# A graph network on one core: the three layers written out, banks that swap per layer, bias rows placed under the statistics, and two weight units per layer subtracted on GpSimd

## The chip, the core and the metric

The kernel runs on one core of one Trainium2 chip. The core has TensorE (PE; its weight loads are listed apart as PEld), VectorE (DVE), ScalarE (ACT), GpSimd (POOL) and SyncE (SP, which issues the DMAs here). The metric is the device time of one execution in microseconds. The time of a kernel is the median of its runs.

## What is computed

Four graph blocks over 128 nodes with 768 features each, one after the other, each followed by a layer norm. The change lies in the first block, which has three layers. `src` and `dst` are 2176 edges.

```python
nodes = node_features @ Wn.T + bn
edge_proj = edge_features @ We.T + be
for l in range(L):                               # L = 3
    msgs = nodes[src] + nodes[dst] + edge_proj
    agg = jax.ops.segment_sum(msgs, dst, num_segments=n)
    combined = jnp.concatenate([nodes, agg], axis=-1)
    h = combined @ W1[l].T + b1[l]               # 1536 in, 768 out
    h = _layernorm(h, ln_g[l], ln_b[l])
    h = jax.nn.relu(h)
    h = h @ W2[l].T + b2[l]                      # 768 in, 768 out
    nodes = h + nodes
qkv = nodes @ Wqkv.T + bqkv                      # then attention, and three more blocks
```

## The kernel before

Every engine has a program of its own, written by hand in a fixed order. The engines meet at semaphores only, and an engine never passes an instruction that waits.

**Split products.** A layer's weights, W1 and W2, are nine units of 128 x 1536 numbers. SyncE loads unit j into the lower half of a ring (line 240). ScalarE casts it to a rounded "high" part in the ring's upper half (`high_part`, L908). The "low" part is the unit less its high part. VectorE subtracts it in place (`low_part`, L1143: ring and highs in, lows out). Activations are split in the same way. A product of x and w is then three products: high x by high w (L595), high x by low w (L597), low x by high w (L602). Units 0 to 5 are W1 (0 to 2 the first half of its 768 outputs, 3 to 5 the second), and 6 to 8 are W2. PE waits for the low part of a unit at its first use (`layer_unit`).

**One layer.** The *front* (`fronts`, L562 and L566) transposes each half of `nodes` into T and multiplies it with the mixing matrix into G, which gives the aggregate. ACT and DVE make high and low parts of both. *W1* (`split_products`): per half 24 products with high inputs (12 chunks, two products each), 12 with low inputs, and a bias row (`add_row`, L412), into A[0] and A[1]. *Norm:* DVE's two `bn_stats` (L1243), aggregate, variance, GpSimd's power -1/2 (L379); DVE and ACT normalise; PE transposes six chunks (L630), three into T[0] and three into T[1]; ACT applies gain, shift and ReLU to the first three, once for the high part and once in full (L954), DVE to the others (L1261, L1265); DVE makes the low parts (L1268, L1271). Ten products with zeros (`keep_warm`, L403) keep PE at work meanwhile. *W2* (L595 to L602 again): per half 12 high products, 6 low ones and a bias row into A[2] and A[3]. *End:* DVE adds each half to `nodes` (L1279), and the next front begins.

**DVE's order at the end of a layer** is: low parts of the chunks, unit 8, unit 0 of the next layer, first half of `nodes`, unit 1 of the next layer, second half of `nodes`. Unit 2 of the next layer comes after its aggregate.

**Loads.** SyncE reloads units 0 to 2 once the first half of W1 is done with its bias row (`layer_read`), 3 to 5 after the second, 6 to 8 after the halves of W2.

**Loops.** Each engine runs the three layers as a hardware loop (PE runs layer 0 apart). Gains and shifts of a layer are first copied to `lncol`, as a loop can't name their columns.

Of the kernel before, what the change touches and what calls it, by code (L numbers as in the profile page):

```python
# [13 lines left out]
P = 128  # L14
# [38 lines left out]


# [52 lines left out]
def gnn_kernel(nc, x_in, src_in, dst_in, edge_in, stream_in, cols_in, rows_in, blk_in, blka_in, att_in, out):  # L107
    ctx = ExitStack()
    with ctx:
# [29 lines left out]
        lncol = sb("lncol", [P, 2 * KC])  # L139
# [92 lines left out]

        scratch = nc.dram_tensor("row_parts", [3, sum(ROW_LEN)], BF16).ap()
# [4 lines left out]
        def _(sp):  # L238
# [49 lines left out]
            def layer_read(l, j):  # L288

                sp.wait_ge(sem("hidden_proj" if j < 6 else "update_proj"),  # L290
                           2 * l + 1 + (j // 3 if j < 6 else int(j > 6)))
                sp.nop(nofuse=True)
                sp.wait_ge(sem(f"weights{j}_in"), 16 * l + (32 if j < PRELUDE else 16))
                sp.nop(nofuse=True)


            with sp.Fori(0, LAYERS - 1) as l:
# [15 lines left out]
            load_vectors("c2")  # L313
            for u in range(U_C1, U_C2):
# [3 lines left out]
            for u in range(U_V, U_V + 3):  # L318
                layer_read(LAYERS - 1, u % REGION)
                load(unit_index(u), place(u), u % REGION)  # L320
            for u in range(U_C2, U_C2 + 3):
                follow(u)
# [36 lines left out]
        def _(pool):  # L359
# [21 lines left out]
            pool.wait_ge(sem("edge_sums"), 1)  # L381
            pool.memset(w_l, 0.0).then_inc(sem("w_zero"), 1)
            pool.memset(w_r, 0.0).then_inc(sem("w_zero"), 1)

            pool.wait_ge(sem("w_zero"), 2)
            pool.wait_ge(sem("wlr"), 1)
            for i, w in enumerate((w_l, w_r)):
                for q in range(2):
                    s = slice(q * O1, (q + 1) * O1)
                    pool.tensor_copy(w[s, q:H1:2, :],  # L390
                                     wlr[s, i * H1 + q:(i + 1) * H1:2].unsqueeze(2).broadcast_to([O1, H1 // 2, P])
                                     ).then_inc(sem("w_lr"), 1)
                    pool.wait_ge(sem("w_lr"), 2 * i + q + 1)
            for n in range(LAYERS + 6):
# [4 lines left out]
        def _(pe):  # L399
# [45 lines left out]
            def layer_unit(l, j):  # L445

                pe.wait_ge(sem("weight_low"), REGION * l + (j + 1))
# [107 lines left out]
            def fronts(l):  # L555

                for half in range(2):
# [6 lines left out]
                    for c in range(HC):  # L564
                        cc = half * HC + c
                        mm = pe.matmul(G[half][:, c * P:(c + 1) * P], nodes[:, cc * P:(cc + 1) * P], mixT[:, :],  # L566
                                       start=True, stop=True)
# [20 lines left out]
            def split_products(l, bank_, b0, xs, bias, done):  # L588

                for k, (high, _, ready, _) in enumerate(xs):  # L590
                    b = b0 + k * HALF
                    ready()
                    if b % UNIT == 0 or k == 0:
                        layer_unit(l, b // UNIT)
                    pe.matmul(bank_[:, 0:HALF], high, highs_r[:, b:b + HALF],  # L595
                              start=(k == 0), stop=False)
                    pe.matmul(bank_[:, 0:HALF], high, lows_r[:, b:b + HALF],  # L597
                              start=False, stop=False)
                for k, (_, low, _, ready) in enumerate(xs):
                    b = b0 + k * HALF  # L600
                    ready()
                    pe.matmul(bank_[:, 0:HALF], low, highs_r[:, b:b + HALF],  # L602
                              start=False, stop=False)
                add_row(bank_, *bias).then_inc(sem(done), 1)
# [8 lines left out]
            def layer(l):  # L613
# [6 lines left out]
                for half in range(2):  # L620
                    split_products(l, A[half], half * 2 * KC * HALF, xs, ("b1", l * D + half * HALF, HALF),
                                   "hidden_proj")
                keep_warm(A[2], W_NORM)

                for c in range(KC):
                    if c < 2:
                        pe.wait_ge(sem("hidden_norm_a"), 2 * l + (c + 1))
                    if c == HC:
                        pe.wait_ge(sem("hidden_norm_b"), l + 1)
                    pe.transpose(T[c // HC][:, (c % HC) * P:(c % HC + 1) * P], norm[:, c * P:(c + 1) * P],  # L630
                                 ident[:, :]).then_inc(sem("hidT_psum"), 1)

                xs = [(hid_high[:, k, :], hid_low[:, k, :],
                       after(("hid_high_a", HC * l + (k + 1)) if k < HC else ("hid_high_b", l + 1)),
                       after(("hid_low", 2 * l + (1 + k // HC)))) for k in range(KC)]
# [5 lines left out]
            with pe.Fori(1, LAYERS) as l:  # L641
# [253 lines left out]
        def _(act):  # L895
# [7 lines left out]
            def high_part(l, j):  # L903

                act.wait_ge(sem(f"weights{j}_in"), 16 * l + (32 if j < PRELUDE else 16))
                act.nop(nofuse=True)
# [20 lines left out]
            def layer(l):  # L927
# [15 lines left out]
                act.nop(nofuse=True)  # L943
                high_part(l + 1, 0)

                act.wait_ge(sem("ln_shift"), l + 1)
                act.activation(norm[:, HALF:D], A[1][:, 0:HALF], ACT.Identity, bias=mrs[:, 0:1],
                               scale=rstd[:, 0:1]).then_inc(sem("hidden_norm_b"), 1)

                act.wait_ge(sem("lncol"), 2 * l + 2)  # L950
                act.wait_ge(sem("hidT_psum"), KC * l + HC)
                for dst, done in ((hid_high, "hid_high_a"), (hidT, "hid_full")):
                    for c in range(HC):
                        act.activation(dst[:, c, :], T[0][:, c * P:(c + 1) * P], ACT.Relu,  # L954
                                       bias=lncol[:, KC + c:KC + c + 1], scale=lncol[:, c:c + 1]
                                       ).then_inc(sem(done), 1)
                for j in (1, 2):
                    high_part(l + 1, j)

            with act.Fori(0, LAYERS) as l:  # L960
                layer(l)
# [146 lines left out]
        def _(v):  # L1108
# [110 lines left out]
            def layer(l):  # L1219

                v.tensor_copy(lncol[:, 0:KC], cols[:, bass.ds(l * KC + COL_LNG, KC)]).then_inc(sem("lncol"), 1)
                v.tensor_copy(lncol[:, KC:2 * KC], cols[:, bass.ds(l * KC + COL_LNB, KC)]).then_inc(sem("lncol"), 1)

# [406 lines left out]
```

## Time and profile before

| what | value |
|---|---|
| median of 3 runs | 267.04 us (266.99 to 269.33) |
| the profiled execution | 269.54 us, of which the span of the profile is 267.8 |
| mean granted TensorE clock | 0.97 |
| PE / DVE / ACT / POOL busy, share of the span | 92% / 79% / 46% / 6% |
| layer 1 (59.60 to 86.56 us) | 26.96 us |

All times inside the execution come from the profiled one and count from its span's start. The 1.74 us that lie around the span belong to the execution's time, too. A matmul's duration overlaps that of the next, so the distance between starts is what one costs. An engine's idle time counts only where another waits for it. A granted clock of 1.00 is 2.4 GHz, 0.50 is 1.2 GHz.

### The profile page before, as it was taken

The page shows a single profiled execution, that of the slowest core. Times are in us where ns is not written, and L with a number is a line of the kernel's source. Part 1 is how long each engine was busy: PE and PEld are TensorE (multiplying, and loading weights), DVE is VectorE, ACT ScalarE, POOL GpSimd, SP SyncE. Part 2 cuts the span into 40 slices and gives each one's busy share as a digit, 9 for nine tenths or more (in the row PEclk, how much of TensorE's full clock was granted, in tenths as well). Part 3 has the DMA queues.
Part 4 walks back from the last instruction along what each step waited for, and adds up shares of the span by engine and source line. Part 5 has one row for each costly group of instructions (what it writes and reads, how often), then busy time and mean ns, then how long its engine had stood idle before and what let it go on. Part 6 is the DMA issues. An engine that isn't in the chain of part 4 may idle for free.

```text
span 267.8 us, 3823 instructions
## 1 busy us (share of the span) xinstructions
PE 247.2 (92%) x1339; PEld 191.6 (72%) x1339; DVE 212.4 (79%) x449; ACT 122.1 (46%) x174; POOL 16.8 (6%) x32
## 2 busy tenths in 40 slices
PE   8997989999999999999989999999999999799970
PEld 4583979589958995886776959566664688589850
DVE  0984899698979897999999788978644338889965
ACT  3252577548754874527184113951331236448100
POOL 4004800000000000000000000000000000000000
PEclk9997799999999999999999999999999999799995
DMA  7999976876597658999949753026053009100001
GB/s 272 404 328 357 419 313 217 345 265 236 186 361 278 235 196 347 406 425 363 357 157 397 296 198 157 0 69 264 11 228 117 0 21 408 44 0 2 0 1 59
DMA packets 12571, 58.50 MB, mean 218 GB/s; under 512 B 2630, under 2 KB 3078, under 8 KB 12422
## 3 DMA queue, kind: packets, MB, share of 16 engines
q1 hardware_dynamic: 12556, 58.30, 57.4%
q8 instruction: 9, 0.15, 0.2%
q14 instruction: 6, 0.05, 0.1%
HBM read 57.82 MB, written 0.47 MB: 218 GB/s over the span
## 4 chain that ended last, share of the span: by engine, by line
PE 41%; DVE 33%; ACT 8%; issue 7%; DMA 5%; SPq 2%; POOL 2%; DVEq 1%; POOLq 0%; ACTq 0%
PE bank L430 6%; DVE lows L1143 5%; DVE highs L1341 5%; PE bank L602 5%; PE bank L595 5%; DVE nodes L1308 4%; PE bank L597 4%; DMA blka<-in_blka 4%; ACT lows L973 3%; PE bank L471 2%; POOL rstd L379 2%; DMA region<-in_rows 1%; DVE norm L1204 1%; PE bank L467 1%; PE bank L469 1%
## 5 line engine op out<-in xcount | busy, mean ns | idle before, releaser
L1143 DVE TENSOR_TENSOR lows<-ring,highs 128x1536 fp32r<-128x1536 f32 x30 | 52.5, 1787 | 0.4
L908 ACT CAST highs<-ring 128x1536 fp32r<-128x1536 f32 x30 | 42.5, 1485 | 7.3 <-DMA ring<-in_stream 7.3
L595 PE MATMUL bank<-highs,act_parts 128*128 128x384 f32 x108 | 38.1, 353 | 1.9 <-ACT act_parts L954 0.8
L597 PE MATMUL bank<-lows,act_parts 128*128 128x384 f32 x108 | 36.3, 336 | 0.0
L403 PE MATMUL bank<-warm 128*128 128x512 bf16 x115 | 30.4, 405 | 1.3 <-POOL warm L360 1.3
L973 ACT CAST lows<-ring 128x1536 fp32r<-128x1536 f32 x14 | 20.4, 1490 | 9.0 <-PE bank L471 5.1
L430 PE MATMUL bank<-ring,actT 128*128 128x384 f32 x72 | 24.5, 490 | 0.0
L595 PEld LDWEIGHTS bank<-highs,act_parts 128*128 128x128 f32 x108 | 20.3, 188 | 5.5 <-issue 2.1
L602 PE MATMUL bank<-highs,act_parts 128*128 128x384 f32 x108 | 20.7, 336 | 0.0
L403 PEld LDWEIGHTS bank<-warm 128*128 128x128 bf16 x115 | 11.1, 103 | 13.2 <-issue 3.1
L597 PEld LDWEIGHTS bank<-lows,act_parts 128*128 128x128 f32 x108 | 20.3, 188 | 0.0
L467 PE MATMUL bank<-lows,act_parts 128*128 128x384 f32 x56 | 19.6, 350 | 0.1
L430 PEld LDWEIGHTS bank<-ring,actT 128*128 128x128 f32 x72 | 13.3, 190 | 8.9 <-issue 0.8
L379 POOL TENSOR_TENSOR rstd<-veps,mhalf 128x1 f32<-128x1 f32 x9 | 5.0, 551 | 226.8 <-DVE veps L1196 157.1
L602 PEld LDWEIGHTS bank<-highs,act_parts 128*128 128x128 f32 x108 | 18.8, 188 | 0.1
L1341 DVE TENSOR_TENSOR highs<-ring,lows 128x1536 fp32r<-128x1536 f32 x10 | 17.3, 1753 | 1.1 <-ACT lows L973 1.1
L469 PE MATMUL bank<-lows,act_parts 128*128 128x384 f32 (+1 forms) x40 | 14.1, 353 | 0.0
L469 PE MATMUL bank<-highs,act_parts 128*128 128x384 f32 x40 | 13.4, 336 | 0.0
L1036 ACT COPY h_nat<-bank 128x384 f32<-128x384 f32 (+1 forms) x8 | 4.1, 513 | 18.2 <-PE bank L430 10.5
L1308 DVE CUSTOM_DVE_ANT_0 nodes<-ring,pair 128x384 f32<-128x384 f32 x24 | 11.9, 555 | 0.1
L832 PEld LDWEIGHTS bank<-actT,ring 128*128 128x128 f32 x96 | 11.3, 193 | 0.7 <-issue 0.5
L1308 DVE CUSTOM_DVE_ANT_0 nodes<-ring,att_c 128x384 f32<-128x384 f32 x24 | 11.8, 554 | 0.0
(228 smaller groups left out, 441.1 us busy)
## 6 DMA issues: line engine op xcount, KB each, us to landing
ring<-in_stream SPq DMA_DIRECT2D x65, 768.0 KB, 6.9
ring<-in_edge SPq DMA_DIRECT2D x2, 768.0 KB, 8.6
region<-in_att SPq DMA_DIRECT2D x1, 1024.0 KB, 4.5
att_c<-in_att SPq DMA_DIRECT2D x1, 768.0 KB, 15.8
pair<-in_att SPq DMA_DIRECT2D x1, 768.0 KB, 8.9
region<-in_att SPq DMA_DIRECT2D x1, 768.0 KB, 6.3
ring<-in_edge SPq DMA_DIRECT2D x1, 640.0 KB, 11.1
x<-in_x SPq DMA_DIRECT2D x1, 384.0 KB, 3.0
```

What stands on the lines that cost most here:

```text
L403: pe.matmul(bank_[:, :], warm[:, 0:P], warm[:, :], start=True, stop=True)
L430: mm = pe.matmul(bank_[:, 0:w], lhsT[:, k, :], ring[:, o:o + w], start=(k == 0), stop=(stop and k == chunks - 1))
L467: pe.matmul(bank_[:, 0:w], high[:, k, :], rounded(wh, w), start=(k == 0 and not after_rows), stop=False)
L469: mm = pe.matmul(bank_[:, 0:w], high[:, k, :], rounded(wl, w), start=False, stop=False)
L595: pe.matmul(bank_[:, 0:HALF], high, highs_r[:, b:b + HALF], start=(k == 0), stop=False)
L597: pe.matmul(bank_[:, 0:HALF], high, lows_r[:, b:b + HALF], start=False, stop=False)
L602: pe.matmul(bank_[:, 0:HALF], low, highs_r[:, b:b + HALF], start=False, stop=False)
L908: act.copy(highs_r[:, u], ring[:, u]).then_inc(sem("weight_high"), 1)
L973: act.copy(rounded(high_place(u), UNIT), ring[:, place(u):place(u) + UNIT]).then_inc(sem("late_high"), 1)
L1143: v.tensor_tensor(lows_r[:, u], ring[:, u], highs_r[:, u].bitcast(F32), ALU.subtract).then_inc(sem("weight_low"), 1)
L1308: v.tensor_tensor_reduce(junk_of_two(), ring[:, at:at + HALF], att[name][:, i * D + half * HALF:i * D + (half + 1) * HALF], 1.0, 0.0, ALU. ...
L1341: v.tensor_tensor(rounded(place(u), UNIT), ring[:, place(u):place(u) + UNIT], rounded(high_place(u), UNIT).bitcast(F32), ALU.subtract).the ...
```

## The change

- The loops over the layers are written out on all engines, and `lncol` is gone: gains and shifts are read from `cols`. A few `nop`s go.
- Even layers have the W1 result in A[0:2] and the aggregate in G, odd layers the other way round (`hidden_banks`, `spare_banks`).
- Bias rows open their banks instead of closing them. b2 of this layer and b1 of the next are written after W1, in place of five (three in the last layer) of the ten `keep_warm` products.
- `split_products` becomes `high_products` and `low_products`. For W2, both halves' high products come before both halves' low products. Loads wait for the high products alone (`hidden_read`, `update_read`).
- The six transposed chunks no longer share two banks by threes: chunk 0 and chunk 1 go to the free ends of the spare banks, 2 and 3 to T[0], 4 and 5 to T[1]. ACT takes four chunks and begins with chunk 0 as soon as it is there; DVE takes two.
- GpSimd subtracts units 2 and 8 of each layer (`subtract_high`), DVE the other seven. GpSimd's fills and copies for a later block (L382 to L390) move from before layer 0 into its end.
- DVE's low parts of unit 0 and unit 1 of the next layer both stand ahead of the halves of `nodes`. ACT casts unit 1 of the next layer before the norm, unit 2 after it.

```diff
+POOL_SLOTS = (2, REGION - 1)
+VECTOR_SLOTS = [j for j in range(REGION) if j not in POOL_SLOTS]
+A_CHUNKS = 4
...
+        hidden_banks = [A[0:2] if l % 2 == 0 else G for l in range(LAYERS)]
+        spare_banks = [G if l % 2 == 0 else A[0:2] for l in range(LAYERS)]
+        chunk_bank = [[s[0][:, HALF:HALF + P], s[1][:, HALF:HALF + P], T[0][:, 0:P], T[0][:, P:2 * P],
+                       T[1][:, 0:P], T[1][:, P:2 * P]] for s in spare_banks]
...
-                sp.wait_ge(sem("hidden_proj" if j < 6 else "update_proj"),
+                sp.wait_ge(sem("hidden_read" if j < 6 else "update_read"),
                            2 * l + 1 + (j // 3 if j < 6 else int(j > 6)))
...
+            def subtract_high(l, j):
+                u = slice(j * UNIT, (j + 1) * UNIT)
+                pool.wait_ge(sem("weight_high"), REGION * l + (j + 1))
+                pool.tensor_tensor(lows_r[:, u], ring[:, u], highs_r[:, u].bitcast(F32), ALU.subtract
+                                   ).then_inc(sem("pool_low"), 1)
+
+            subtract_high(0, 2)
+            for l in range(LAYERS):
+                reciprocal_deviation(l)
+                subtract_high(l, REGION - 1)
+                subtract_high(l + 1, 2)
...
                 for half in range(2):
-                    split_products(l, A[half], half * 2 * KC * HALF, xs, ("b1", l * D + half * HALF, HALF),
-                                   "hidden_proj")
-                keep_warm(A[2], W_NORM)
+                    b0 = half * 2 * KC * HALF
+                    high_products(l, hidden_banks[l][half], b0, xs).then_inc(sem("hidden_read"), 1)
+                    low_products(hidden_banks[l][half], b0, xs).then_inc(sem("hidden_proj"), 1)
+                first_rows(A[2:4], "b2", l * D, HALF, stop=True)
+                if l + 1 < LAYERS:
+                    first_rows(spare_banks[l], "b1", (l + 1) * D, HALF, stop=True)
+                keep_warm(T[0], W_NORM - (5 if l + 1 < LAYERS else 3))
...
-                for half in range(2):
-                    split_products(l, A[2 + half], (2 * 2 * KC + half * KC) * HALF, xs,
-                                   ("b2", l * D + half * HALF, HALF), "update_proj")
+                for half in range(2):
+                    high_products(l, A[2 + half], (2 * 2 * KC + half * KC) * HALF, xs).then_inc(sem("update_read"), 1)
+                for half in range(2):
+                    low_products(A[2 + half], (2 * 2 * KC + half * KC) * HALF, xs).then_inc(sem("update_proj"), 1)
...
-                high_part(l + 1, 0)
+                for j in range(2):
+                    high_part(l + 1, j)
...
                 for dst, done in ((hid_high, "hid_high_a"), (hidT, "hid_full")):
-                    for c in range(HC):
-                        act.activation(dst[:, c, :], T[0][:, c * P:(c + 1) * P], ACT.Relu,
+                    for c in range(A_CHUNKS):
+                        act.wait_ge(sem("hidT_psum"), KC * l + (c + 1 if c < 2 else 4))
+                        act.activation(dst[:, c, :], chunk_bank[l][c], ACT.Relu,
...
-                for j in (1, 2):
-                    high_part(l + 1, j)
+                high_part(l + 1, 2)
...
+                low_part(l + 1, 0)
+                v.wait_ge(sem("hid_full"), A_CHUNKS * (l + 1))
+                v.tensor_tensor(of(hid_low, 0, A_CHUNKS), of(hidT, 0, A_CHUNKS),
+                                of(hid_high, 0, A_CHUNKS).bitcast(F32), ALU.subtract).then_inc(sem("hid_low"), 1)
...
-                low_part(l, 8)
+                low_part(l + 1, 1)
                 for half in range(2):
-                    low_part(l + 1, half)
                     v.wait_ge(sem("update_proj"), 2 * l + (half + 1))
```

What stands where on the engines that meet at a layer's end, first VectorE, from the shift and gain of its own chunks (hidT) to the two additions to nodes. Before:

```order
L1261 TENSOR_SCALAR hidT<-bank,lncol 128x128 [waits lncol,hidT_psum]
L1261 TENSOR_SCALAR hidT<-bank,lncol 128x128 x2
L1265 TENSOR_SCALAR act_parts<-hidT 128x384 [waits vector_step]
L1268 TENSOR_TENSOR act_parts<-hidT,act_parts 128x384 [waits hid_full]
L1271 SCALAR_TENSOR_TENSOR act_parts<-hidT,act_parts 128x384 [waits hid_high_b]
L1143 TENSOR_TENSOR lows<-ring,highs 128x1536 [waits weight_high]
L1143 TENSOR_TENSOR lows<-ring,highs 128x1536 [waits weight_high]
L1279 TENSOR_TENSOR nodes<-bank,nodes 128x384 [waits update_proj]
L1143 TENSOR_TENSOR lows<-ring,highs 128x1536 [waits weight_high]
L1279 TENSOR_TENSOR nodes<-bank,nodes 128x384 [waits update_proj]
```

The same stretch of VectorE in the changed kernel (its line numbers are its own; L1188 is the subtraction of a unit, L1318 the addition to nodes):

```order
L1297 TENSOR_SCALAR hidT<-bank,cols 128x128 [waits hidT_psum]
L1297 TENSOR_SCALAR hidT<-bank,cols 128x128
L1306 TENSOR_SCALAR act_parts<-hidT 128x256 [waits vector_step]
L1188 TENSOR_TENSOR lows<-ring,highs 128x1536 [waits weight_high]
L1309 TENSOR_TENSOR act_parts<-hidT,act_parts 128x512 [waits hid_full]
L1312 SCALAR_TENSOR_TENSOR act_parts<-hidT,act_parts 128x256 [waits hid_high_b]
L1188 TENSOR_TENSOR lows<-ring,highs 128x1536 [waits weight_high]
L1318 TENSOR_TENSOR nodes<-bank,nodes 128x384 [waits update_proj] x2
```

Two subtractions stand where three stood; both are ahead of the two additions, and one has moved in ahead of the chunks' low parts.

GpSimd, from its last set-up step to the powers (rstd) of the layers. Before:

```order
L382 MEMSET region 128x1536 [waits edge_sums,rows_one]
L383 MEMSET region 128x1536
L390 COPY region<-wlr 64x6x128 [waits wlr,w_zero]
L390 COPY region<-wlr 64x6x128 [waits w_lr] x3
L379 TENSOR_TENSOR rstd<-veps,mhalf 128x1 [waits ln_var,w_lr]
L379 TENSOR_TENSOR rstd<-veps,mhalf 128x1 [waits ln_var] x8
```

In the changed kernel (L396 is the power, L402 the subtraction of a unit, L412 to L420 the fills and copies):

```order
L402 TENSOR_TENSOR lows<-ring,highs 128x1536 [waits weight_high,rows_one]
L396 TENSOR_TENSOR rstd<-veps,mhalf 128x1 [waits ln_var]
L402 TENSOR_TENSOR lows<-ring,highs 128x1536 [waits weight_high] x2
L412 MEMSET region 128x1536 [waits edge_sums]
L413 MEMSET region 128x1536
L420 COPY region<-wlr 64x6x128 [waits wlr,w_zero]
L420 COPY region<-wlr 64x6x128 [waits w_lr] x3
L396 TENSOR_TENSOR rstd<-veps,mhalf 128x1 [waits ln_var,w_lr]
L402 TENSOR_TENSOR lows<-ring,highs 128x1536 [waits weight_high] x2
```

Seven subtractions have come in, one ahead of the first power and two behind each layer's; the fills and copies stand behind those of layer 0.

## Rows read from the trace of the kernel before

**Rows 1.** Busy time by stretch, layer 1: window and length, PE, PEld, DVE, ACT, POOL, clock, DMA.
```profile
59.60:86.56 26.96, 26.38 (x147) 22.34 (x147) 23.87 (x33) 17.28 (x20) 0.55 (x1) 1.00 0.71 261
```

**Rows 2.** Order of time, layer 1, PE in W1: start, duration, engine, line, operation.
```profile
61.85 0.42 PE L595 MATMUL bank<-highs,act_parts 128*128 128x384 f32 x1
...
66.10 2.24 PE L602 MATMUL bank<-highs,act_parts 128*128 128x384 f32 x12
68.28 0.33 PE L412 MATMUL bank<-row,ones 3*128 x1
68.54 0.44 PE L595 MATMUL bank<-highs,act_parts 128*128 128x384 f32 x1
```

**Rows 3.** Order of time, layer 1, from the second statistics into W2.
```profile
75.35 0.56 DVE L1243 BATCH_NORM_STATS2 stats<-bank 128x6 f32<-128x384 f32 x1
...
76.50 0.55 POOL L379 TENSOR_TENSOR rstd<-veps,mhalf 128x1 f32<-128x1 f32 x1 [26.44 <-DVE veps L1250]
...
77.67 1.22 PE L630 MATMUL bank<-ident,norm 128*128 128x128 f32 x6
78.60 1.16 ACT L954 ACTIVATE act_parts<-bank,lncol 128x128 fp32r<-128x128 f32 x3 [0.59 <-PE bank L630]
78.93 1.05 DVE L1261 TENSOR_SCALAR hidT<-bank,lncol 128x128 f32<-128x128 f32 x3 [0.86 <-PE bank L630]
79.19 0.44 PE L595 MATMUL bank<-highs,act_parts 128*128 128x384 f32 x1 [0.30 <-ACT act_parts L954]
...
80.01 0.36 DVE L1265 TENSOR_SCALAR act_parts<-hidT 128x384 fp32r<-128x384 f32 x1
80.68 2.88 ACT L908 CAST highs<-ring 128x1536 fp32r<-128x1536 f32 x2
```

**Rows 4.** Order of time, end of layer 1 and the next front.
```profile
81.78 3.42 DVE L1143 TENSOR_TENSOR lows<-ring,highs 128x1536 fp32r<-128x1536 f32 x2
...
85.12 0.55 DVE L1279 TENSOR_TENSOR nodes<-bank,nodes 128x384 f32<-128x384 f32 x1
...
86.56 0.55 PE L562 MATMUL bank<-ident,nodes 128*128 128x128 f32 x3
...
87.25 0.55 DVE L1279 TENSOR_TENSOR nodes<-bank,nodes 128x384 f32<-128x384 f32 x1
...
88.83 0.42 PE L595 MATMUL bank<-highs,act_parts 128*128 128x384 f32 x1
```

**Rows 5.** GpSimd's copies and VectorE's subtractions at 26 to 32 us; last, L1143's min/median/max.
```profile
26.38 0.82 POOL L390 COPY region<-wlr 64x768 f32<-64x768 f32 x1
27.25 2.24 POOL L390 COPY region<-wlr 64x768 f32<-64x768 f32 x1
29.56 2.23 POOL L390 COPY region<-wlr 64x768 f32<-64x768 f32 x1
...
26.62 2.19 DVE L1143 TENSOR_TENSOR lows<-ring,highs 128x1536 fp32r<-128x1536 f32 x1
28.73 2.37 DVE L1143 TENSOR_TENSOR lows<-ring,highs 128x1536 fp32r<-128x1536 f32 x1
...
L1143 DVE TENSOR_TENSOR lows<-ring,highs x30: 1748/1751/2374, 26.6 to 114.7; 128x1536 fp32r<-128x1536 f32 x30
```

**Rows 6.** PE's longest early wait; then PE busy by stretch, clock, DMA share and GB/s.
```profile
22.11 0.40 PE L547 MATMUL bank<-blka 64*128 64x24 f32 x2 [1.49 <-DMA blka<-in_blka]
...
24.00:26.00 2.00, 2.00 (x6) 0.50 1.01 415
...
28.00:30.00 2.00, 2.00 (x12) 0.56 1.03 424
```

**Rows 7.** Order of time, layer 0: PE's wait for unit 2, units 6 and 7, statistics.
```profile
37.37 0.44 PE L595 MATMUL bank<-highs,act_parts 128*128 128x384 f32 x1 [0.61 <-DVE lows L1143]
...
44.80 3.43 DVE L1143 TENSOR_TENSOR lows<-ring,highs 128x1536 fp32r<-128x1536 f32 x2
...
48.29 0.56 DVE L1243 BATCH_NORM_STATS2 stats<-bank 128x6 f32<-128x384 f32 x1
```

More of the change, by code:

```diff
@@ L288, in layer_read @@
             def layer_read(l, j):
-                sp.wait_ge(sem("hidden_proj" if j < 6 else "update_proj"),
+                sp.wait_ge(sem("hidden_read" if j < 6 else "update_read"),
                            2 * l + 1 + (j // 3 if j < 6 else int(j > 6)))
-                sp.nop(nofuse=True)
                 sp.wait_ge(sem(f"weights{j}_in"), 16 * l + (32 if j < PRELUDE else 16))
-                sp.nop(nofuse=True)
-            with sp.Fori(0, LAYERS - 1) as l:
+            for l in range(LAYERS - 1):
                 for j in range(REGION):
@@ L565, in fronts @@
                         cc = half * HC + c
-                        mm = pe.matmul(G[half][:, c * P:(c + 1) * P], nodes[:, cc * P:(cc + 1) * P], mixT[:, :],
-                                       start=True, stop=True)
+                        mm = pe.matmul(spare_banks[l][half][:, c * P:(c + 1) * P], nodes[:, cc * P:(cc + 1) * P],
+                                       mixT[:, :], start=True, stop=True)
                     mm.then_inc(sem("agg_psum"), 1)
@@ L601, in split_products @@
                     ready()
-                    pe.matmul(bank_[:, 0:HALF], low, highs_r[:, b:b + HALF],
-                              start=False, stop=False)
-                add_row(bank_, *bias).then_inc(sem(done), 1)
+                    mm = pe.matmul(bank_[:, 0:HALF], low, highs_r[:, b:b + HALF],
+                                   start=False, stop=True, skip_group_check=True)
+                return mm
             def after(*waits):
@@ L1239, in layer @@
                     low_part(l, j)
+                hb = hidden_banks[l]
                 for half in range(2):
                     v.wait_ge(sem("hidden_proj"), 2 * l + (half + 1))
-                    step(v.bn_stats(stats[:, 6 * half:6 * half + 6], A[half][:, 0:HALF]))
+                    step(v.bn_stats(stats[:, 6 * half:6 * half + 6], hb[half][:, 0:HALF]))
                     if half == 0:
@@ L1246, in layer @@
                         low_part(l, 7)
[L1248 to L1251 removed]
+                row_stats(l)
                 v.tensor_scalar(mrs[:, :], mv[:, 0:1], rstd[:, 0:1], -1.0, ALU.mult, ALU.mult
                                 ).then_inc(sem("ln_shift"), 1)
[L1254 removed]
@@ L1255, in layer @@
-                normalise(norm[:, P:HALF], A[0][:, P:HALF]).then_inc(sem("hidden_norm_a"), 1)
+                normalise(norm[:, 0:P], hb[0][:, 0:P]).then_inc(sem("hidden_norm_a"), 1)
+                normalise(norm[:, P:HALF], hb[0][:, P:HALF]).then_inc(sem("hidden_norm_a"), 1)
                 v.wait_ge(sem("hidT_psum"), KC * l + KC)
-                v.wait_ge(sem("lncol"), 2 * l + 2)
-                for c in range(HC):
-                    cc = HC + c
-                    ins = v.tensor_scalar(hidT[:, cc, :], T[1][:, c * P:(c + 1) * P], lncol[:, cc:cc + 1],
-                                          lncol[:, KC + cc:KC + cc + 1], ALU.mult, ALU.add)
@@ L1263, in layer @@
-                step(ins)
-                full, high = hidT[:, HC:2 * HC, :].rearrange("p k n -> p (k n)"), half_of(hid_high, 1)
-                v.tensor_scalar(high, full, 0.0, None, ALU.max).then_inc(sem("hid_high_b"), 1)
-                v.wait_ge(sem("hid_full"), HC * l + HC)
-                v.tensor_tensor(half_of(hid_low, 0), half_of(hidT, 0), half_of(hid_high, 0).bitcast(F32),
-                                ALU.subtract).then_inc(sem("hid_low"), 1)
+                for c in range(A_CHUNKS, KC):
+                    ins = v.tensor_scalar(hidT[:, c, :], chunk_bank[l][c],
+                                          cols[:, COL_LNG + l * KC + c:COL_LNG + l * KC + c + 1],
+                                          cols[:, COL_LNB + l * KC + c:COL_LNB + l * KC + c + 1], ALU.mult, ALU.add)
@@ L1279, in layer @@
                     v.tensor_tensor(nh, A[2 + half][:, 0:HALF], nh, ALU.add).then_inc(sem("nodes"), 1)
-            LINKS = 4
-            at = done[0]
-            with v.Fori(0, LAYERS) as l:
-                done[0] = l * LINKS + at
+            for l in range(LAYERS):
                 layer(l)
-            done[0] = at + LAYERS * LINKS
             weighed = [0]
```

96 lines of the change are left out of this document (51 added, 45 removed).

## The prediction

> **What bounds the kernel now.** I read the busy time by stretch first. A graph layer lasts 26.96 us, and in it TensorE is busy for 26.38 us, VectorE for 23.87, ScalarE for 17.28 and GpSimd for 0.55 [rows 1]. So TensorE leads, VectorE is close behind, and GpSimd is free. Then I read the order of time in layer 1. I count from S, the start of the second statistics instruction of the layer (75.35 there), since every layer passes it.
>
> From the first W1 product (61.85) to S it is 13.50 us, and TensorE never stops: 24 high-input products to 66.10, 12 low ones to 68.28, a bias row, and the second half from 68.54 [rows 2]. One product costs about 0.175 us (4.25 us for the first 24).
>
> After S a chain of small steps runs through four engines: statistics, GpSimd's power at S+1.15, transposes from S+2.32, ScalarE's first ReLU only at S+3.25, the first W2 product at S+3.84 [rows 3].
>
> Then VectorE is the bound. It subtracts units 8 and 0 (S+6.4 to S+9.8), adds the first half of the nodes at S+9.77, subtracts unit 1 and adds the second half at S+11.90. TensorE's next front starts at S+11.21 and the next W1 product 2.27 us later [rows 4].
>
> Layer 0 has its own stall: TensorE waits for VectorE's unit 2 at 37.37, and S stands at 48.29 because VectorE's units 6 and 7 end at 48.23 [rows 7].
>
> **The change, step by step.** The sum is made on the profiled execution (269.54 us: span 267.8 and 1.74 around it). The median of the runs is 267.04, 2.5 lower, and I carry the difference over to it unchanged.
>
> *Bias rows.* A W1 half costs 36 products and a row: 68.54 - 61.85 = 6.69 us [rows 2]; without the row 36 x 0.175 = 6.30. With 0.25 for the last product to land, W1 to S takes 2 x 6.30 + 0.25 = 12.85 in place of 13.50: **-0.65 per layer** after layer 0. The four rows go under the statistics, where five warm products leave; TensorE waits there for the norm anyway (transposes at S+2.32), so they cost nothing. Were that cover too short, each would cost at most the 0.26 between 68.28 and 68.54 [rows 2].
>
> *Chunk banks apart, ACT takes four.* The first ReLU need not wait for three transposes: it starts 0.4 us after the first one, at about S+2.75, not S+3.25. TensorE's own transposes end near S+3.55, so its first W2 product moves only from S+3.84 to about S+3.65. ScalarE then has eight ReLU steps at 0.35 ([rows 3]: six from 78.60 to 80.68). The last ends at S+5.7, and the cast of unit 2 (1.44 us, half of the pair at 80.68) at about **S+7.2**. That time matters below.
>
> *All high W2 products before the low ones.* With two rows gone, TensorE's W2 work is 36 x 0.175 = 6.3 us: free of waits it would end at S+9.95.
>
> *Two units go to GpSimd.* VectorE loses 1.75 us twice per layer. What does GpSimd's subtraction cost? No row shows it. The nearest is GpSimd's copy of 768 columns: 0.82 us when undisturbed [rows 5]. Twice the columns and two inputs instead of one give 4 x 0.82 = **3.3 us**, which I take. The bounds are 1.64 (second input free) and 4.9 (the write takes its own turn, 6 x 0.82).
>
> The same rows show the price of doing it beside VectorE. The second and third copies took 2.24 and 2.23 us, and VectorE's two subtractions beside them 2.19 and 2.37, where the median of 30 is 1.751 [rows 5]. The times fit two engines that take turns whole: the first subtraction, issued at 26.62 while the first copy ran to 27.20, lost 0.44; the copy issued at 27.25 ended at 29.49, just 0.8 after that subtraction's end at 28.81; the next subtraction ended 1.75 after the copy. Whoever asks first goes next. The Trainium skill says the same (SBUF — State Buffer, Who interferes with whom): a VectorE instruction with two inputs in SBUF and a GpSimd instruction that reads SBUF exclude each other, by an exclusive lock that is held for the whole instruction. The trace agrees, by the 2.24 us of a 0.82 us copy. The skill also has a price (GPSIMD Engine Reference, Elementwise — side-by-side cycle accounting): 4497 ns for a two-input add of 2048 columns, by which I estimate 3.4 us for 1536 columns and a sum 0.3 us above mine.
>
> *Unit 8* starts after the power, at S+1.75, and ends at S+5.05. VectorE mostly reads PSUM then. Its ReLU copy, from SBUF to SBUF (0.36 us, ready at S+4.46 since two chunks replace three), may wait to S+4.95. Unit 0 follows to S+7.0, then the low part of the first four chunks (512 columns, about 0.65) to S+7.6.
>
> *Unit 2* is asked for at S+7.2, while that runs; so GpSimd is next in turn, from S+7.55 to S+10.85. Behind it wait VectorE's low part of the last two chunks (to S+11.2) and unit 1 (to S+12.85), and behind these the first half of the nodes: S+13.35. TensorE does the low products that it can until about S+9.0 and then stands for the last chunks until S+11.1. The next front starts at **S+13.3 instead of S+11.2: +2.1**, in all three layers (the third delays the query projection). Without the turn-taking it would start at S+9.95.
>
> *Front to W1.* The halves of the nodes now come 0.5 us apart, not 2.1 [rows 4], so the front has no wait inside: 2.0 us, not 2.27, **-0.25**.
>
> *Layer 0.* Unit 2 is off VectorE, so its later subtractions start earlier by 1.75 us, less what it then waits for ScalarE's casts, which come one per 1.4 us (about 0.7). S is still set by units 6 and 7: about 47.25, **-1.0**. *Query stage:* one subtraction less before its low parts, **-0.3**. Loops written out, and earlier loads after the high products, I price at nothing: ScalarE's casts are hidden under W1, and without that cover each layer would gain or lose at most one 1.44 us cast.
>
> *Clock.* TensorE would stand 2.1 us in one piece. Rows show one such case: after 1.49 us without work (up to 22.11) the granted clock was 0.50, the 1.2 GHz level, in 24 to 26, and still 0.56 on average in 28 to 30 [rows 6]. A fall after S+11 would put the rest of the low products and the front at half speed. The eight low products left (1.4 us) and the front (2.0 us) would then take up to 3.4 us more; most of the former is covered by VectorE's unit 1, and the clock may be back in the front. I take **+0.8** per layer, with 0 and 2.2 as bounds.
>
> Sum: 3 x 2.1 - 2 x (0.65 + 0.25) - 1.0 - 0.3 = +3.2 without the clock (270.2), and +5.6 with it: **272.6 us**.
>
> **Rivals.**
> - *The clock holds* (2.4 GHz throughout): 270.2. For it: a good part of TensorE's wait is cut in two (2.1 and then 0.7 us). Against it: 1.49 us was enough.
> - *GpSimd's subtraction is short*, at 1.64 us. Unit 8 disturbs nothing, unit 2 ends at S+9.0, the nodes come at S+10.7 and the front starts at S+11.2: no loss there. Sum: -1.8 - 1.3 = -3.1, 263.9. It is even at 2.5 us (front at S+12.2), above that slower. For it speaks only that a second input might be read beside the first.
> - *No turn-taking between two subtractions*: front at S+9.95, 3 x (-1.25) - 3.1 = -6.9, **260.2**, faster. Against it stand the four stretched instructions; for it, that these were copies with one, broadcast input on 64 partitions.
> - *GpSimd is slower*, 4.9 us: unit 8 ends at S+6.65, front at about S+16, 3 x 4.8 - 3.1 = +11.3, 278.3.
>
> **Chances.** Turns at about 3.3 us with the clock falling 0.38 (the forecast, 270.8 to 275), with the clock held 0.17, short 0.15, no turns 0.20, slow 0.10. 1% is 2.7 us, about what a measurement of this kernel can tell from no change. Faster by more: all of no turns and half of short, 0.27. Within 1%: the rest of short and the lower part of the held clock, 0.17. Slower: 0.56. The range 260 to 277 leaves out half of no turns and most of slow, 0.18.
>
> **What would show it.** In the changed profile GpSimd's subtractions should last 3 us or more, and longer when VectorE is in its own; VectorE's short low part of two chunks (about 0.4 us of work) should show 3 us and more, or unit 1 nearly 5. The first ReLU at S+2.75, W1 to S in 12.85, and the next front at S+13.3 are the steps; granted clock of 0.5 somewhere in the W2 stretch would confirm the last term. A front before S+11 with VectorE's subtractions all at 1.75 would make the prediction wrong; so would a cast of unit 2 that ends after S+8, since then unit 1 goes first and GpSimd waits.

## The result, and the profile of the changed kernel

The changed kernel takes 271.73 us (median of 24 runs, 269.41 to 276.28), the kernel before 267.23 us on the same chips (24 runs, 266.20 to 271.15). The ratio is 1.0142, with a 95% interval of 1.0116 to 1.0168: slower by 1.4%, or 3.1 to 4.5 us.

| what | before | after |
|---|---|---|
| profiled execution (span) | 269.54 us (267.8) | 270.79 us (269.0) |
| PE / DVE / ACT / POOL busy | 92 / 79 / 46 / 6% | 91 / 78 / 46 / 14% |
| first W1 product of layer 0 | 32.99 | 30.57 |
| S of the three layers | 48.29, 75.35, 102.33 | 43.58, 72.69, 100.92 |
| first W1 product to S | 15.30, 13.50, 13.50 | 13.01, 12.96, 12.91 |
| S to the next front | 11.30, 11.21, 11.22 | 13.32, 13.35, 13.27 |
| query front to the end | 154.25 | 154.8 |

S is, as in the prediction, the start of a layer's second statistics; a front is the first product of TensorE with the new nodes, after layer 2 that of the query stage.

The two profiled executions differ by less than the medians. Layer 0 starts 2.4 us earlier in the second one. The clock fell in the prologue of the profile of before [rows 6] and not in that of after. TensorE sets the pace there in both: it has the same wait of 0.51 us for ScalarE (up to 27.09 before, 25.35 after), and the three transposes behind it last 0.87 us before and 0.52 after. That execution of before was itself 2.3 us above the median of 267.23, so I take no part of these 2.4 us for the change. That last step is argued, not shown: there is one profile of before, and none of the seven experiments has the fall.

The layer window of after, which answers [rows 1] (columns as there):

```profile
56.90:86.04 29.14, 25.95 (x145) 23.09 (x144) 24.01 (x28) 18.06 (x22) 10.99 (x8) 0.97 0.66 244
```

VectorE does five instructions fewer (28, not 33), among them two subtractions of 1.75 us, and yet is busy for as long as before (24.01 us, 23.87 there). The order of time in layer 1 shows where that time is, from S into the next W1 (answers [rows 3, 4]; start, duration, engine, line, operation):

```profile
72.58 0.82 PE L442 MATMUL bank<-row,ones 3*128 3x384 bf16 x4
72.69 0.56 DVE L1284 BATCH_NORM_STATS2 stats<-bank 128x6 f32<-128x384 f32 x1 [1.11 <-PE bank L637]
...
74.36 3.47 POOL L402 TENSOR_TENSOR lows<-ring,highs 128x1536 fp32r<-128x1536 f32 x1
...
75.54 1.61 ACT L998 ACTIVATE act_parts<-bank,cols 128x128 fp32r<-128x128 f32 x4 [0.19 <-PE bank L671]
...
76.14 0.42 PE L626 MATMUL bank<-highs,act_parts 128*128 128x384 f32 x1
...
77.19 0.78 DVE L1306 TENSOR_SCALAR act_parts<-hidT 128x256 fp32r<-128x256 f32 x1
...
77.89 1.75 DVE L1188 TENSOR_TENSOR lows<-ring,highs 128x1536 fp32r<-128x1536 f32 x1
...
78.40 1.51 ACT L953 CAST highs<-ring 128x1536 fp32r<-128x1536 f32 x1
...
79.56 0.68 DVE L1309 TENSOR_TENSOR act_parts<-hidT,act_parts 128x512 fp32r<-128x512 f32 x1
...
79.99 3.58 POOL L402 TENSOR_TENSOR lows<-ring,highs 128x1536 fp32r<-128x1536 f32 x1 [2.17 <-ACT highs L953]
...
80.17 3.68 DVE L1312 SCALAR_TENSOR_TENSOR act_parts<-hidT,act_parts 128x256 fp32r<-128x256 f32 x1
...
83.77 1.75 DVE L1188 TENSOR_TENSOR lows<-ring,highs 128x1536 fp32r<-128x1536 f32 x1
83.90 1.68 PE L637 MATMUL bank<-highs,act_parts 128*128 128x384 f32 x8 [2.10 <-DVE act_parts L1312]
85.44 1.01 DVE L1318 TENSOR_TENSOR nodes<-bank,nodes 128x384 f32<-128x384 f32 x2
86.04 0.55 PE L593 MATMUL bank<-ident,nodes 128*128 128x128 f32 x3 [0.46 <-DVE nodes L1318]
...
88.01 0.42 PE L626 MATMUL bank<-highs,act_parts 128*128 128x384 f32 x1
```

The pair to look at is 79.99 and 80.17. GpSimd asks for unit 2 when ScalarE's cast ends, while VectorE is in the low part of the first four chunks. VectorE's low part of the last two chunks (256 columns, some 0.4 us of work) then lasts 3.68 us and ends 0.3 us after GpSimd. TensorE, eight products short, stands 2.10 us for it, and behind it VectorE still has unit 1 before the nodes.

Both subtractions as groups (min/median/max ns, first and last start). GpSimd's is twice as long as VectorE's, and none of VectorE's 23 is stretched, since what waits is the short instruction ahead of them:

```profile
L402 POOL TENSOR_TENSOR lows<-ring,highs x7: 3455/3547/3724, 28.4 to 108.0; 128x1536 fp32r<-128x1536 f32 x7
...
L1188 DVE TENSOR_TENSOR lows<-ring,highs x23: 1745/1751/1760, 25.3 to 111.9; 128x1536 fp32r<-128x1536 f32 x23
```

The clock in the same execution, around the end of layer 0 and the start of the query stage (window, length, PE busy, granted clock, DMA share, GB/s):

```profile
54.00:56.00 2.00, 1.29 (x6) 0.84 0.95 359
56.00:58.00 2.00, 2.00 (x10) 0.50 0.80 326
58.00:60.00 2.00, 2.00 (x16) 0.80 0.09 37
...
114.00:116.00 2.00, 1.81 (x6) 0.50 1.02 424
116.00:118.00 2.00, 2.00 (x8) 0.50 1.01 421
118.00:120.00 2.00, 2.00 (x8) 0.50 1.02 369
```

After the same wait (2.08, 2.10 and 2.09 us) the clock fell to the 1.2 GHz level in layers 0 and 2, and not in layer 1.

### The profile page after: what moved, and what is told of

Read it like the earlier page. It is cut to its first block, busy times and chain, and to the rows that moved or that the text cites. A ratio compares the mean times of both kernels' runs of the same rounds, so it can differ in the third digit from the quotient of the medians.

```text
span 269.0 us, 3564 instructions
## 1 busy us (share of the span) xinstructions
PE 244.4 (91%) x1330; PEld 193.2 (72%) x1330; DVE 209.7 (78%) x433; ACT 124.2 (46%) x180; POOL 38.7 (14%) x39
## 4 chain that ended last, share of the span: by engine, by line
PE 49%; DVE 31%; ACT 6%; DMA 5%; issue 4%; SPq 2%; POOL 2%; POOLq 0%; DVEq 0%
PE bank L460 9%; DVE lows L1188 6%; PE bank L637 4%; DVE act_parts L1312 4%; DMA blka<-in_blka 4%; PE bank L498 3%; PE bank L500 3%; PE bank L502 3%; DVE highs L1373 3%; PE bank L626 3%; PE bank L628 3%; ACT lows L1018 3%; PE bank L597 2%; POOL rstd L396 2%; DMA region<-in_rows 1%
## 5 line engine op out<-in xcount | busy, mean ns | idle before, releaser
L1188 DVE TENSOR_TENSOR lows<-ring,highs 128x1536 fp32r<-128x1536 f32 x23 | 39.5, 1752 | 1.8 <-ACT highs L953 1.7
L626 PE MATMUL bank<-highs,act_parts 128*128 128x384 f32 x108 | 37.4, 347 | 0.8 <-DVE act_parts L1306 0.8
L396 POOL TENSOR_TENSOR rstd<-veps,mhalf 128x1 f32<-128x1 f32 x9 | 5.0, 552 | 194.9 <-DVE veps L1241 194.9
L402 POOL TENSOR_TENSOR lows<-ring,highs 128x1536 fp32r<-128x1536 f32 x7 | 24.9, 3551 | 31.1 <-ACT highs L953 31.1
L637 PE MATMUL bank<-highs,act_parts 128*128 128x384 f32 x108 | 22.1, 350 | 6.3 <-DVE act_parts L1312 6.3
L433 PE MATMUL bank<-warm 128*128 128x512 bf16 x102 | 26.3, 395 | 1.3 <-POOL warm L377 1.3
L637 PEld LDWEIGHTS bank<-highs,act_parts 128*128 128x128 f32 x108 | 19.5, 193 | 7.2 <-DVE act_parts L1312 7.2
L626 PEld LDWEIGHTS bank<-highs,act_parts 128*128 128x128 f32 x108 | 20.3, 188 | 2.7 <-DVE act_parts L1306 1.7
L433 PEld LDWEIGHTS bank<-warm 128*128 128x128 bf16 x102 | 9.5, 101 | 11.5 <-issue 2.7
L500 PE MATMUL bank<-lows,act_parts 128*128 128x384 f32 (+1 forms) x40 | 15.2, 380 | 0.0
L500 PE MATMUL bank<-highs,act_parts 128*128 128x384 f32 x40 | 13.5, 338 | 0.0
```

What stands on the lines that cost most here:

```text
L402: pool.tensor_tensor(lows_r[:, u], ring[:, u], highs_r[:, u].bitcast(F32), ALU.subtract).then_inc(sem("pool_low"), 1)
L433: pe.matmul(bank_[:, :], warm[:, 0:P], warm[:, :], start=True, stop=True)
L500: mm = pe.matmul(bank_[:, 0:w], high[:, k, :], rounded(wl, w), start=False, stop=False)
L626: pe.matmul(bank_[:, 0:HALF], high, highs_r[:, b:b + HALF], start=False, stop=True, skip_group_check=True)
L637: mm = pe.matmul(bank_[:, 0:HALF], low, highs_r[:, b:b + HALF], start=False, stop=True, skip_group_check=True)
L1188: v.tensor_tensor(lows_r[:, u], ring[:, u], highs_r[:, u].bitcast(F32), ALU.subtract).then_inc(sem("weight_low"), 1)
```

## The experiments

The theory is that the turns of GpSimd's unit 2 with VectorE make the loss. Each experiment is compared with the kernel before on its own chip, so the ratios can be compared with each other better than the times. e2, e3 and e7 have four runs each, the other experiments eight to ten. The last column is the distance from S to the front in layers 0, 1 and 2.

| kernel | us | ratio to before, 95% | S to front |
|---|---|---|---|
| after | 271.73 | 1.0142 [1.0116, 1.0168] | 13.32, 13.35, 13.27 |
| unit 2 back on VectorE (e1) | 268.31 | 1.0007 [0.9966, 1.0047] | 14.62, 10.36, 10.30 |
| unit 2 on GpSimd, later (e2) | 262.07 | 0.9763 [0.9682, 0.9845] | 10.31, 10.35, 10.30 |
| warm products in the wait (e3) | 271.63 | 1.0133 [1.0062, 1.0203] | 13.30, 13.35, 13.27 |
| no unit on GpSimd (e4) | 267.72 | 0.9984 [0.9944, 1.0024] | 12.08, 10.20, 9.96 |
| e1, fills later (e5) | 263.38 | 0.9867 [0.9825, 0.9909] | 10.38, 10.38, 10.29 |
| e4, fills later (e6) | 266.31 | 0.9995 [0.9952, 1.0037] | 10.21, 10.20, 9.97 |
| fills in place of unit 2 (e7) | 261.11 | 0.9774 [0.9702, 0.9847] | 10.31, 10.37, 10.30 |

### Unit 2 later (e2)

One line ahead of GpSimd's second subtraction makes it wait until VectorE is through with unit 1:

```diff
                 subtract_high(l, REGION - 1)
+                pool.wait_ge(sem("weight_low"), len(VECTOR_SLOTS) * (l + 1) + 2)
                 subtract_high(l + 1, 2)
```

> The change with one wait more: GpSimd begins unit 2 of the next layer only when VectorE's unit 1 is done. Theory (turns): VectorE's low part and unit 1 run at their own lengths, GpSimd's 3.5 us then lie beside the additions to the nodes and the aggregate, which read PSUM, and unit 2 is ready before TensorE's ninth W1 chunk; 259 to 260. Rival (GpSimd's subtraction is too long to be hidden anywhere: TensorE then waits in W1 for unit 2, or the front's split is held back): 263 to 268.

It measured 262.07 us, 9.7 us less than the changed kernel on its chips, and 2.4% less than the kernel before (1.6 to 3.2%). Order of time at the end of layer 1 (S at 69.20):

```profile
76.66 0.41 DVE L1313 SCALAR_TENSOR_TENSOR act_parts<-hidT,act_parts 128x256 fp32r<-128x256 f32 x1
76.99 1.75 DVE L1189 TENSOR_TENSOR lows<-ring,highs 128x1536 fp32r<-128x1536 f32 x1
78.70 0.56 DVE L1319 TENSOR_TENSOR nodes<-bank,nodes 128x384 f32<-128x384 f32 x1
78.82 3.49 POOL L402 TENSOR_TENSOR lows<-ring,highs 128x1536 fp32r<-128x1536 f32 x1 [4.50 <-DVE lows L1189]
79.55 0.49 PE L594 MATMUL bank<-ident,nodes 128*128 128x128 f32 x3
```

The low part takes its 0.41 us and the front comes 3 us sooner. GpSimd does the same work in the same time; only its place has changed. So the loss is in when unit 2 is subtracted, not in that GpSimd does it.

### Unit 2 back on VectorE (e1, and e5 without its collision)

The first form gives unit 2 to VectorE, in its W1 stretch (the last line is for the unit that follows the three layers):

```diff
-POOL_SLOTS = (2, REGION - 1)
+POOL_SLOTS = (REGION - 1,)
...
-            subtract_high(0, 2)
...
-                subtract_high(l + 1, 2)
...
+                low_part(l, 2)
                 for half in range(2):
                     v.wait_ge(sem("agg_high"), 2 * l + (half + 1))
...
+            low_part(LAYERS, 2)
```

> The change with unit 2 subtracted by VectorE again (behind the aggregate and the low part of the nodes); GpSimd keeps unit 8 alone. S is the start of a layer's second statistics. Theory (turns: GpSimd's unit 2 holds back VectorE's low part of the last chunks and unit 1): both last their own 0.4 and 1.75 us, the next front starts near S+10 instead of S+13.3, TensorE's clock does not fall in W2, and the time is 271.7 - 3 x 3.3 - about 2 = about 260. Rival (the loss comes from the new order: both units of the next layer ahead of the nodes, low products last): the front stays near S+12 to S+13 and the time at 268 or above.

Its time was 268.31 us where the theory had said about 260; by its time this stood with the rival. The trace told why: layers 1 and 2 did what the theory said (fronts at S+10.36 and S+10.30), and layer 0 did worse than the changed kernel (S+14.62). There GpSimd's two fills and four copies for the attention weights, which had come behind unit 2, now came right behind unit 8. Order of time in layer 0 (S at 44.88):

```profile
46.57 3.47 POOL L402 TENSOR_TENSOR lows<-ring,highs 128x1536 fp32r<-128x1536 f32 x1
...
49.40 3.42 DVE L1305 TENSOR_SCALAR act_parts<-hidT 128x256 fp32r<-128x256 f32 x1
49.97 1.39 POOL L410 MEMSET region<- 128x1536 f32 x1
51.28 1.39 POOL L411 MEMSET region<- 128x1536 f32 x1
52.74 6.93 POOL L418 COPY region<-wlr 64x768 f32<-64x768 f32 x4
...
52.88 0.44 PE L624 MATMUL bank<-highs,act_parts 128*128 128x384 f32 x1 [2.83 <-DVE act_parts L1305]
```

VectorE's ReLU copy, from SBUF to SBUF with one input, starts at 49.40. It does not end until both fills have (52.67): it ends at 52.82, and TensorE stands 2.83 us. The copies then lie beside VectorE's two low parts and unit 1, which last 1.31, 1.04 and 2.37 us where 0.68, 0.41 and 1.75 stand without them. So the edit had taken one collision away and made another. The next kernel takes that away, too:

```diff
                 if l == 0:
+                    pool.wait_ge(sem("weight_low"), len(VECTOR_SLOTS) + 2)
                     pool.wait_ge(sem("edge_sums"), 1)
                     pool.memset(w_l, 0.0).then_inc(sem("w_zero"), 1)
```

> Unit 2 is VectorE's, in its W1 stretch, as in e1, and GpSimd's two fills and four copies at the end of layer 0 now wait for VectorE's unit 1. Theory (in e1 layer 0 lost to these fills and copies, its front at S+14.62 where layers 1 and 2 had S+10.3): the front of layer 0 comes at S+10.3 too, 4.3 us sooner, and the ReLU copy of layer 0 lasts under 1 us, not 3.42; the time falls from 268.3 to 264, at most 265.5. Rival (the fills are beside the point, VectorE is simply full in layer 0): front of layer 0 at S+13 or later and 267.5 or more.

It measured 263.38 us, ratio 0.9867 [0.9825, 0.9909]. In layer 0 (S at 44.41):

```profile
48.93 0.77 DVE L1306 TENSOR_SCALAR act_parts<-hidT 128x256 fp32r<-128x256 f32 x1
...
53.94 0.56 DVE L1318 TENSOR_TENSOR nodes<-bank,nodes 128x384 f32<-128x384 f32 x1
54.04 1.39 POOL L411 MEMSET region<- 128x1536 f32 x1 [4.48 <-DVE lows L1187]
```

The ReLU copy is back at 0.77, the fills lie behind the nodes, and the front comes at S+10.38, all as expected. With unit 2 on VectorE the loss is gone as well.

### No unit on GpSimd (e4, and e6 without its collision)

VectorE takes unit 2 in W1, unit 8 where it took unit 0, and units 0 and 1 ahead of the two halves of the nodes, as in the kernel before:

```diff
-POOL_SLOTS = (2, REGION - 1)
+POOL_SLOTS = ()
...
-                low_part(l + 1, 0)
+                low_part(l, REGION - 1)
...
-                low_part(l + 1, 1)
                 for half in range(2):
+                    low_part(l + 1, half)
                     v.wait_ge(sem("update_proj"), 2 * l + (half + 1))
```

> The change without GpSimd's subtractions: VectorE does unit 8 ahead of the chunks' low parts, units 0 and 1 each ahead of a half of the nodes as before, and unit 2 behind the low part of the nodes. What is left is bias rows, banks and order. Theory: no turns, but VectorE is the bound again at the layer's end; W1 to S is 12.9, the next W1 product stands near S+13.1 instead of S+13.46, together about -4 against the kernel before: 263. Rival (bias rows and banks bring nothing): 267.

It measured 267.72 us, not the expected 263, and in its layer 0 the copies lay beside VectorE's part of W2 again. The next kernel adds the wait ahead of the fills:

> All nine units are VectorE's, as in e4, and GpSimd's fills and copies wait for VectorE's unit 1. Theory: the front of layer 0 at S+10.2 in place of S+12.08, as in layers 1 and 2 of e4, and 265.8 in place of 267.7; that is what the rest of the change brings without GpSimd, 1 to 2 us. Rival (the fills cost nothing there, since TensorE had other work): 267.5 to 268.

It measured 266.31 us, ratio 0.9995 [0.9952, 1.0037]. The front of layer 0, then VectorE's work in W1 of layer 1, without and with the later fills (two kernels, S at 44.83 and 44.88):

```profile
56.91 0.55 PE L590 MATMUL bank<-ident,nodes 128*128 128x128 f32 x3 [1.09 <-DVE nodes L1316]
...
62.90 1.02 DVE L1274 TENSOR_TENSOR act_parts<-pair,act_parts 128x384 fp32r<-128x384 f32 x2
63.84 5.09 DVE L1185 TENSOR_TENSOR lows<-ring,highs 128x1536 fp32r<-128x1536 f32 x3
```

```profile
49.39 0.29 DVE L1305 TENSOR_SCALAR act_parts<-hidT 128x256 fp32r<-128x256 f32 x1
...
55.09 0.49 PE L591 MATMUL bank<-ident,nodes 128*128 128x128 f32 x3
...
60.84 2.28 DVE L1275 TENSOR_TENSOR act_parts<-pair,act_parts 128x384 fp32r<-128x384 f32 x2
63.04 6.34 DVE L1186 TENSOR_TENSOR lows<-ring,highs 128x1536 fp32r<-128x1536 f32 x3
```

The front of layer 0 moved by 1.87 us, as expected, and yet the ratio did not: the change without the move to GpSimd stands even with the kernel before, and the 1 to 2 us that were expected of it did not come. From S to S it wins 0.73 us in layer 2 (26.25 where it was 26.98). In layer 1 it loses 1.30 (28.36 where it was 27.06). The loss is that of GpSimd's copies, which the added wait put into that W1 (four in 6.82 us, 0.82 each when undisturbed [rows 5]). Beside them VectorE's low parts of the aggregate and units 3 to 5 take 2.28 and 6.34 us, where they take 1.02 and 5.09 in e4, which has the same order without the copies there. TensorE waits 1.4 us for these units in e6 and not at all in e4, and from the first W1 product to S it is 15.29 us against 13.19. So in e6 the wait moved the collision instead of ending it. Other kernels whose copies come that late pay for it there, too: 13.68 us in e2 and 14.51 in e5, where their layer 2 has 12.91 and 13.20. The row at 49.39 gives the undisturbed ReLU copy, 0.29 us: in the changed kernel unit 8 costs it 0.5.

### Fills in place of unit 2 (e7)

Does it matter that GpSimd reads? Three fills take the place of the subtraction, at the same time and as long:

```diff
-                subtract_high(l + 1, 2)
+                pool.wait_ge(sem("weight_high"), REGION * (l + 1) + 3)
+                for i, a in enumerate((2.0, 2.0, 2.5)):
+                    if i:
+                        pool.wait_ge(sem("filled"), 2 * l + i)
+                    pool.memset(lows_r[:, int(a * UNIT):3 * UNIT].bitcast(F32), 0.0
+                                ).then_inc(sem("filled" if i < 2 else "pool_low"), 1)
```

> As the changed kernel, but GpSimd only writes zeros over unit 2 of the low parts of each next layer, in three fills of together about 3.5 us, at the time at which it would subtract; it reads nothing there, and these low parts are left out of the result. Theory (the turns are between a GpSimd instruction that reads SBUF and a VectorE instruction with two inputs in SBUF): the low part of the last two chunks lasts about 0.4 us in place of 3.68, unit 1 1.75, the front comes at S+10.3 and the time is 262, as when unit 2 comes later. Rival (any GpSimd instruction shuts VectorE out, or it is the writing that does): the low part lasts 2 us or more, the front comes at S+12 to S+13.3, 268 to 272.

It measured 261.11 us, ratio 0.9774 [0.9702, 0.9847]. Layer 0 (S at 42.89):

```profile
50.10 3.62 POOL L413 MEMSET lows<- 128x1536 f32 x3 [2.14 <-ACT highs L958]
50.30 0.41 DVE L1317 SCALAR_TENSOR_TENSOR act_parts<-hidT,act_parts 128x256 fp32r<-128x256 f32 x1
50.64 1.75 DVE L1193 TENSOR_TENSOR lows<-ring,highs 128x1536 fp32r<-128x1536 f32 x1
52.34 0.56 DVE L1323 TENSOR_TENSOR nodes<-bank,nodes 128x384 f32<-128x384 f32 x1
...
53.20 0.49 PE L598 MATMUL bank<-ident,nodes 128*128 128x128 f32 x3
```

GpSimd is busy for 3.62 us, as long as with the subtraction, in the same place, and VectorE's low part (two inputs in SBUF) takes its 0.41, and unit 1 its 1.75. So a GpSimd instruction that only writes does not hold up a VectorE instruction with two inputs, and one that reads does, be it this subtraction or the one-input copies of [rows 5]. In the first form of e1 the fills did hold up the ReLU copy with one input. The Trainium skill draws the line in the same place (SBUF — State Buffer, Who interferes with whom): it counts a VectorE instruction with two SBUF inputs as excluded only against a GpSimd instruction that reads SBUF, and one in a two-port mode against GpSimd without that limit. The rows of e7 and e1 agree, with 0.41 us beside fills for the one and 3.42 us beside fills for the other, if the ReLU copy runs in such a mode. No row names its mode. Its pace fits one: 0.36 us for 384 columns [rows 3] and 0.29 for 256 make some 0.55 ns per column, half of the subtraction's 1.14 (1.75 us for 1536).

### Warm products in the wait (e3)

Nine products on the warm-up tile go to TensorE ahead of the last chunks' low products, in the first half of W2, so that it does not stand idle:

```diff
-            def low_products(bank_, b0, xs):
+            def low_products(bank_, b0, xs, warm_at=None):
...
+                    if k == warm_at:
+                        keep_warm(T[0], 9)
...
+                                 A_CHUNKS if half == 0 else None).then_inc(sem("update_proj"), 1)
```

> The change with nine products with zeros put into TensorE's wait in W2, ahead of the low products of the last two chunks; the turns stay as they are. Theory (part of the loss is TensorE's clock, which falls to 0.5 after a wait of 2.1 us): the granted clock stays at 1.00 from layer 0 into the query stage and the time falls by about 2.4 to 269.3. Rival (the clock costs nothing, since VectorE sets the pace there): the time stays at 271.7.

It measured 271.63 us, where 271.73 stood without; the 2.4 us of the theory did not come. With four runs its ratio is known to 0.7%, so a gain below 2 us can't be ruled out. Windows of e3 (columns as above):

```profile
56.00:58.00 2.00, 1.53 (x14) 1.00 0.77 313
...
114.00:116.00 2.00, 2.00 (x14) 1.00 1.03 427
...
144.00:146.00 2.00, 2.00 (x6) 0.53 1.00 390
146.00:148.00 2.00, 2.00 (x13) 0.62 1.02 415
```

The clock stayed at the 2.4 GHz level through all three layers. From the front of layer 0 to the next S it is 14.88 us (56.83 to 71.71), in the changed kernel 15.79, so the fall there had cost 0.9 us. The query stage, which ran at the high clock now, gave nothing: from its front to the end it is 155.2 us against 154.8. A new fall at 144 to 148 us, where the changed kernel had none, may hold part of that (the last section has more on it).

## Why the prediction was right

**The turns.** Each step of the prediction for W2 stands in the rows of layer 1 (S at 72.69). First ReLU: S+2.85, said S+2.75. First W2 product: S+3.45, said S+3.65. ReLU copy to S+5.28, stretched by unit 8; unit 0 to S+6.95, said S+7.0; cast of unit 2 to S+7.22, said S+7.2. Unit 2 to S+10.88, said S+10.85; the last chunks' low part to S+11.16, said S+11.2; unit 1 to S+12.83, said S+12.85; front at S+13.35, said S+13.3. Three layers give +6.2 us, said +6.3. e2, e5 and e7 take the turns away in three ways, and the front comes at S+10.3 or S+10.4 each time (said S+9.95, for TensorE free of waits).

**GpSimd's duration.** Said 3.3 us, from 0.82 us for a copy. It is 3.46 us for unit 8 and 3.72 at most. The estimate from the Trainium skill's figure (GPSIMD Engine Reference, Elementwise — side-by-side cycle accounting) was 3.4, and the rows bear it out. The front does not show the 0.2: unit 2's row begins at S+7.30, when the input is there, and not at S+7.55, when VectorE's low part ends, as I had reckoned. The rivals with 1.64 and 4.9 us are out by these rows. The turns had been read off [rows 5] a little too neatly: the copy ends 0.68 us after the first subtraction (said 0.8), and the second subtraction 1.61 after the copy (said 1.75). The reading as turns stands.

**Bias rows.** First W1 product to S in 12.96 and 12.91 us, said 12.85 (13.50 before). The four rows lie from 72.58 to 73.40, under the statistics, and cost nothing. Front to W1 at full clock: 1.97 us (86.04 to 88.01), said 2.0.

**Layer 0 was mis-sized.** Said -1.0 us, and it is -2.3 (15.30 to 13.01). I had let the later subtractions gain 1.75 less 0.7 of waiting for casts. In fact units 3 to 5 start 4.03 us after the first W1 product, where it was 6.11, and TensorE has no wait left. So all of the stall is gone (15.30 less the 13.50 of the other layers is 1.8), and the bias rows give their 0.5 here, too. Order of time of VectorE there (first W1 product at 30.57; answers [rows 7]):

```profile
34.60 5.09 DVE L1188 TENSOR_TENSOR lows<-ring,highs 128x1536 fp32r<-128x1536 f32 x3 [0.57 <-ACT highs L953]
39.62 0.56 DVE L1284 BATCH_NORM_STATS2 stats<-bank 128x6 f32<-128x384 f32 x1
40.21 3.43 DVE L1188 TENSOR_TENSOR lows<-ring,highs 128x1536 fp32r<-128x1536 f32 x2
43.58 0.57 DVE L1284 BATCH_NORM_STATS2 stats<-bank 128x6 f32<-128x384 f32 x1
```

**The clock was mis-sized, too, on the same side.** Said +0.8 in each of three layers. It fell in two. After layer 0 it cost 0.9 us, and in the query stage nothing that the time to the end shows. e3 keeps it up and wins nothing that can be measured. Of the 2.4 us in the sum, 0.9 are left. This error, like that of layer 0, made the forecast too slow.

**Query stage.** Said -0.3; from the front to the end it is +0.55 (154.25 to 154.8), and no experiment came below 154.5. This term had the wrong sign; what keeps the stage from being shorter stays open.

The sum by the stretches of the two profiles, from layer 0's first W1 product on: -2.3 in layer 0's W1, +6.2 from the turns, -0.9 between fronts and S (that is +0.9 for the clock and -0.9 twice for bias rows and front), +0.55 at the end, together +3.6 us. That is inside the measured 3.1 to 4.5, and below the +5.6 forecast. So the mechanism that decided was the one named, and two side terms, layer 0 and the clock, were each wrong by more than 1 us. The rival with the clock held (+3.2) is nearer to this sum than the forecast. Its condition failed, since the clock fell in two layers; but the fall cost little, and e3, which took it away, was not measurably faster. That 271.73 lies so near to the forecast's 272.6 is in part luck: the medians are 4.5 us apart, the upper end of the interval. The rival without turn-taking is what e2 and e7 build: 260.2 said, 262.07 and 261.11 measured.

## What to carry to other kernels

Work moved to GpSimd is not free because GpSimd idles: a GpSimd instruction that reads SBUF shuts out VectorE's two-input instructions for its whole length (3.68 us for 0.41 us of work here), so look at which VectorE instruction will be next when GpSimd's input becomes ready, and who waits for that. A short one on the way to TensorE is the worst place; one wait that puts GpSimd's work behind it turned 1.4% lost into 2.4% won here. When an experiment moves such work, look where the GpSimd instructions queued behind it land: they collided in layer 0 of e1 and e4, and in W1 of layer 1 once a wait had sent them there.

## What was not expected of the hardware

- VectorE need not be next in turn. In e1 its ReLU copy started at 49.40, in the last 0.6 us of GpSimd's unit 8, and then waited for two more GpSimd instructions that started after it (fills at 49.97 and 51.28). The prediction's "whoever asks first goes next" holds for the copies of [rows 5] and not there.
- A fill of 1536 columns takes 1.39 us on GpSimd, a two-input subtraction of as many 3.46.
- The granted clock fell after a 2.1 us wait of TensorE in two layers out of three, with the same instructions ahead of it.
- e1, e3, e4 and e7 show a clock fall between 134 and 148 us, behind the query's front. From that front to the end they take 155.2 to 157.3 us; the five kernels without it (before, after, e2, e5, e6) take 154.25 to 154.8. What sets it off stays open.
